# Mixture-of-experts dispatch on one core: the counts of group 5 placed ahead of the last solve's join, and the routing of group 7 placed ahead of the remaining shared expert

**Profile.** The page is one execution under the profiler, slowest core; times in us unless marked ns, Lnnn a source line. Parts: engine busy times, 40 slices in busy tenths (PEclk is TensorE's granted clock), DMA queues, the critical chain, the costliest instruction groups (busy, mean ns, idle before and its releaser), DMA issues. The chain is left out here.

```text
span 2790.2 us, 53680 instructions
## 1 busy us (share of the span) xinstructions
PE 2368.8 (85%) x19286; PEld 1818.1 (65%) x19286; DVE 2016.5 (72%) x4822; ACT 1293.0 (46%) x3118; POOL 842.1 (30%) x698
## 2 busy tenths in 40 slices
PE   7999998997648998888888888977586938899798
PEld 6777776885536777667676777756464826677454
DVE  4889884333368898888888888997754447895673
ACT  0444442121356777767676677763121314353232
POOL 2111100000122333333333333335873067540110
PEclk9999998998569999999999999988688978899799
DMA  4221001011402222222211112223312932110000
GB/s 156 74 75 30 14 8 50 23 29 64 130 21 50 54 54 54 54 55 54 49 45 49 48 50 51 50 73 97 87 30 84 320 106 75 47 40 1 27 21 27
DMA packets 274614, 169.24 MB, mean 61 GB/s; under 512 B 182863, under 2 KB 250590, under 8 KB 274000
## 3 DMA queue, kind: packets, MB, share of 16 engines
q1 hardware_dynamic: 248221, 140.55, 17.7%
q0 software_dynamic: 26112, 25.03, 3.4%
HBM read 99.49 MB, written 73.45 MB: 62 GB/s over the span
## 5 line engine op out<-in xcount | busy, mean ns | idle before, releaser
L1405 POOL TENSOR_TENSOR qd<-decay,qm 114x456 f32<-114x456 f32 x128 | 163.6, 1297 | 557.5 <-DVE qm L1604 469.9
L2358 PEld LDWEIGHTS d_ps<-d_xT,resid 128*128 128x128 f32 x1024 | 196.7, 193 | 46.1 <-issue 28.9
L2358 PE MATMUL d_ps<-d_xT,resid 128*128 128x228 f32 x1024 | 215.3, 362 | 12.3 <-DMA d_xT<-normed_t 12.3
L1585 DVE TENSOR_TENSOR ue<-ue,elim_tmp 128x30 f32<-128x30 f32 (+14 forms) x480 | 210.4, 438 | 16.8
L2983 POOL DMA_INDIRECT s_eo<-rows_y,slots_all x128 | 156.4, 1222 | 147.1 <-POOLq L2795 109.1
L1647 DVE SCALAR_TENSOR_TENSOR y_v<-raw,taps,y_v 128x228 f32<-128x228 f32 x384 | 163.6, 499 | 48.4 <-ACT y_v L2025 48.4
L1583 DVE TENSOR_TENSOR elim_tmp<-ue 128x30 f32<-128x30 f32 (+14 forms) x480 | 178.7, 372 | 25.7 <-issue 10.3
L1987 ACT ACTIVATE decay<-d_ps,gates 114x114 f32<-114x114 f32 x512 | 138.0, 362 | 85.0 <-DVE nt L1617 52.4
L1647 DVE SCALAR_TENSOR_TENSOR y_qk<-raw,taps,y_qk 128x228 f32<-128x228 f32 x384 | 144.9, 452 | 23.3 <-ACT y_qk L2025 23.3
L2334 PE MATMUL d_ps<-y_qk 64*114 64x228 f32 x512 | 74.0, 412 | 99.2 <-DVE nt L1617 60.5
L1998 ACT ACTIVATE gl<-upto,gates 114x114 f32<-114x114 f32 x512 | 156.1, 392 | 0.5 <-PE d_ps L2346 0.2
(11 more groups left out here) (371 smaller groups left out, 5665.0 us busy)
## 6 DMA issues: line engine op xcount, KB each, us to landing
rows_x<-zero_row SPq DMA_DIRECT2D x4, 2048.0 KB
ue<-blocks_n SPq DMA_DIRECT2D x16, 512.0 KB, 5.2
blocks_u<-ue SPq DMA_DIRECT2D x16, 512.0 KB, 2.8
blocks_v<-on SPq DMA_DIRECT2D x16, 512.0 KB, 2.9
e_x<-rows_x SPq DMA_DIRECT2D x32, 256.0 KB, 4.5
e_gu<-L_ffn_w_gate_up SPq DMA_DIRECT2D x32, 256.0 KB, 4.5
rows_y<-e_y SPq DMA_DIRECT2D x32, 256.0 KB, 3.6
blocks_n<-nt SPq DMA_DIRECT2D x96, 64.0 KB
```

Source lines behind the costliest of these rows:

```text
L1405: pool.tensor_tensor(qd[p.par][s][:, hs(u), :].rearrange("p (a o b) t -> p a o b t", o=2, b=2)[:, :, o], e[o][:, :, :].rearrange("p (a b) ...
L1585: step = dve.tensor_tensor(ue[:, 0:j, j + 1:], ue[:, 0:j, j + 1:], part, ALU.subtract)
L2358: last = pe.matmul(ps[:, f % 2, (t % 2) * W:(t % 2 + 1) * W], w_qkv[:, k, t * 128:(t + 1) * 128], xT[:, k, :], start=(k == 0), stop=(k == ...
```

**Timings so far.**

| what | value |
|---|---|
| time, median of 3 | 2786.33 us (2784.88 to 2786.79) |
| the profiled execution's own time | 2791.91 us |
| its span | 2790.2 us |
| busy share PE / DVE / ACT / POOL | 85% / 72% / 46% / 30% |
| granted TensorE clock, mean | 0.92 of full speed |
| granted clock at 2000 to 2050 / 2050 to 2100 / 2100 to 2140 us | 0.68 / 0.90 / 0.89 |
| POOL busy at 2000 to 2050 / 2050 to 2100 / 2100 to 2140 us | 34.83 / 40.03 / 18.58 us |
| last scatter begins | 2131.78 us |
| last addition of the shared expert begins | 2127.00 us |
| first load of the next stage | 2138.86 us |

**Reference program.**

```python
h = h + _L0_attn_ref(_layernorm(h), ...)      # delta rule, solved in blocks
h = h + _L0_ffn_ref(_layernorm(h), ...)
h = h + _L1_attn_ref(_layernorm(h), ...)
h = h + _L1_ffn_ref(_layernorm(h), ...)

# _L0_ffn_ref
logits = x @ gate_w.T
topk_w, topk_idx = jax.lax.top_k(softmax(logits), 4)
topk_w = topk_w / jnp.sum(topk_w, axis=-1, keepdims=True)
...
counts = segment_sum(ones_like(e_s), e_s, num_segments=32)
pos = arange(t * 4) - (cumsum(counts) - counts)[e_s]     # row within its expert
slot = minimum(pos, 256)
buf = zeros((32, 257, h)).at[e_s, slot].set(x[t_s])      # the dispatch
gu = einsum('ech,ehi->eci', buf[:, :256], w_gate_up)
expert_out = einsum('eci,eih->ech', _silu_and_mul(gu), w_down)
...                                                      # gathered back, times topk_w
shared = _silu_and_mul(x @ shared_w_gate_up) @ shared_w_down
return routed + shared
```

**Modification.** No instruction is added or removed; the order of calls changes in two engines' lists. On TensorE `counts(5)` moves from behind the second half's `join`, `value` and `inverse` to ahead of them. At the very end, `gate_logits(7)` moves ahead of `gate_up(3)` and `counts(7)` ahead of `down(2)`. On VectorE the steps of group 7 move up by one to two places each among the steps of the shared expert. The other lists, those of ScalarE, GpSimd and the DMA queue, stay as they are.

```diff
@@ VectorE, last_turns @@
                     add_shared(0)
                     statistics(7)
                     shared(2)
+                    normalise(7)
                     add_shared(1)
-                    normalise(7)
+                    choose(7)
                     shared(3)
+                    place(7)
                     add_shared(2)
-                    choose(7)
+                    share(7)
                     shared(4)
                     add_shared(3)
-                    place(7)
-                    share(7)
                     for g in range(5, GROUPS):
                         shared(g)
                         add_shared(g - 1)
@@ TensorE, last_turns @@
                     gate_logits(5)
                     outputs(r, 0)
                     outputs(r, 1)
+                    counts(5)
                     join(r, 2, False)
                     join(r, 3, False)
                     value(r, 2, False)
                     value(r, 3, False)
                     inverse(r, 2)
                     inverse(r, 3)
-                    counts(5)
                     substitute(r, 0, 2)
@@ TensorE, last_turns @@
                     gate_up(2)
                     down(1)
                     turn(7)
+                    gate_logits(7)
                     gate_up(3)
+                    counts(7)
                     down(2)
-                    gate_logits(7)
                     gate_up(4)
                     down(3)
-                    counts(7)
                     gate_up(5)
                     down(4)
```

**Estimate beforehand.** GpSimd's back-to-back scatters were taken to bound the end of the dispatch, idling 10.05 us before group 7. Group 7's 4.5 us gain less 0.5 us for group 5's counts gave 4.0 us, to 2782.3 us, range 2778.0 to 2787.0.

**Outcome.** About level: a run takes 0.19% less time than it did.

| what | before | after |
|---|---|---|
| median of 20 runs each, taken together | 2791.86 us (2784.55 to 2795.72) | 2785.36 us (2780.05 to 2792.24) |
| ratio | | 0.9981, 95% interval 0.9974 to 0.9988 |
| the profiled execution's span | 2790.2 us | 2787.4 us |
| GpSimd's idle time before group 7 | 10.05 us | 6.00 us |
| last scatter begins | 2131.78 us | 2128.35 us |

The change is a small gain: 0.19%, or 5.3 us of 2791.86 (3.4 to 7.3 by the interval). The means of the 20 runs, 2791.15 and 2785.89 us, lie that far apart; the two medians lie 6.5 us apart. Single executions of one kernel lie 11 to 12 us apart, so one pair of times says nothing here. The two profiled spans differ by 2.8 us.

The account below looks back on a forecast made before the run.

Parts of the forecast that it names:

- That the gain would reach the end whole: End of the dispatch: 4.5 us gained for group 7's slots, below GpSimd's 10.05 us idle, all reaches the stage's end.
- The size for group 7: Group 7: logits at about 2091, ended near 2093, slots ready near 2105 instead of 2109.5 us; 4.5 us gained.
- The counts of group 5: Group 5: counts about 5 us earlier gain nothing; moved into the solve's chain they may delay it by about 0.5 us.
- The sum: Whole kernel: 4.5 - 0.5 = 4.0 us gained, to 2782.3 us.
- the chances: Whole kernel: faster by over 0.2% 0.22, within 0.2% 0.71, slower 0.07.
- The way to the other side: Counts' delay and half-speed TensorE on logits and gate-up eat the gain, next stage's products slower: about 2789 us; no separate chance.

**Why the prediction was right, and where it was off.**

**The main cause.** The time falls by 0.19% (ratio 0.9981, 0.9974 to 0.9988; 5.3 us, with 3.4 to 7.3 by the interval) because the slots of the last routing group, group 7, are ready sooner: its gate logits and its counts now go ahead of products of the shared expert that they stood behind. This accounts for 3.4 to 4 us of it; the rest stays open. GpSimd's idle time ahead of that group's scatters shrinks from 10.05 to 6.00 us. A fixed point for comparing traces are the gate powers, the delta rule's last work on GpSimd, ahead of the moved calls of group 7. With group 7's calls moved alone the idle time shrinks to 6.33 us, and the stretch from the gate powers to the next stage from 86.94 to 83.24 us; with both halves that is 82.97 us. Leaving four scatters out of the kernel before (5.7 us of GpSimd) made that stretch 5.87 us shorter, so the scatters were the limit and their start was worth its full time.

**That the gain would reach the end whole.** The prediction took everything under the idle time of 10.05 us as gain. The slots came 3.48 us sooner and the next stage 3.44 us, so this held, but with almost no room left. It had weighed only GpSimd's idle time and not what the same reordering does to the shared expert. That work's last addition moved from 2127.00 to 2134.16 us. The gate-up product of group 4 started 3.53 us later, the down product of group 3 then had to wait for an addition that now stands behind placing (the wait is 2.63 us), and two down products ran at a low clock, 3.64 and 3.07 us instead of 1.89 and 1.95. The last addition ends 0.57 us ahead of the next stage. In the changed kernel with four scatters left out, the stage became only 0.43 us shorter, where the kernel before gave 5.87. A longer step forward for the scatters would have been lost to it. That all of the gain still reached the end was luck: nothing in the prediction had made sure of it.

**The size for group 7.** The prediction had logits at 2091 us, slots at 2105 and 4.5 us gained. Measured were 2090.61 us, slots at 2106.05 and 3.48 us, 4.0 with the 0.53 us later start of the gate powers taken out. The terms that were mis-sized are the two products of TensorE that ran at a low clock (granted 0.53 and 0.61). The logits took 3.18 us, where 1.69 had been measured before and an end near 2093 us was assumed; VectorE read them at 2093.83. The gate-up product behind them took about 5.3 us (2093.60 to 2098.88), more than the 3.3 to 4.8 us allowed; with group 7 moved alone it took 5.40. The counts took back a part: 0.44 us, from 2098.72 to 2099.16, where about 1 us was allowed. The order was as told: placing stood behind the second product of the shared expert's group 3, which waited for the down product.

**The counts of group 5.** The prediction said that this half gains nothing, since the memset that waits for the join still stands ahead of placing and GpSimd's powers wait for the mean squares. The trace agrees: placing follows the memset at once (2038.17 and 2038.68 us), where before it waited 3.01 us more for the counts; group 5's scatters start 2.1 us sooner and the wait for the mean squares grows from 0.41 to 3.07 us. With this move alone the ratio was 1.0003 (0.9992 to 1.0014) and the idle time before group 7 stayed at 9.74 us. Its cost was put at 0.5 us. From the moment when TensorE is free for the counts or the join to the gate powers it took 16.72 us before, 17.46 in the changed kernel and 17.02 with the counts alone, but also 17.07 with the counts in the old place and group 7 moved. The last value and the 17.46 each hold a group of products that ran slower than its like in the other traces; without them 0.3 us are left, which the repeated runs cannot show.

**The sum.** 4.0 us were forecast, against 5.3 us (3.4 to 7.3) by the repeated runs and 2.8 us between the two profiled spans. The forecast time of 2782.3 us was counted from 2786.33, the median of three runs, where 20 runs have a median of 2791.86: the starting point was 5.5 us too low, more than the whole effect. From 2791.86 the same gain leads to 2787.9, above the upper end of the range, 2787.0. That the measured 2785.36 lies inside it is in part luck, as the gain between the medians was 6.5 us. The ratio lies at the edge of the 0.2% that the chances spoke of, and its interval reaches to both sides of it. The traces account for 3.44 us at the start of the next stage, of which 0.6 us are lost there again, in this pair of executions, to a later second block of rows. What makes the repeated runs' middle 5.3 us rather than 3 to 4 stays open; 3.44 us lies just inside the lower end of the interval. With group 7 alone the ratio was 0.9990 (0.9980 to 1.0001), which does not tell the two apart either.

**The way to the other side.** The prediction feared a half-speed stretch on the logits and the gate-up product. It came: the granted clock at 2085 to 2100 us is 0.77 instead of 0.89, and 0.53 over the logits alone. It cost 1.5 us on the logits and about 0.5 us on the gate-up product (5.3 us against 4.78), and left most of the gain standing.

The Trainium skill, Perfetto Trace Analysis, section What "DMA-bound" means, lists an issuing engine whose track is solid with DMA slices, and says that such a window is descriptor generation and not data movement. The trace agrees so far: GpSimd shows a slice of 1.12 us every 1.42 us, while the DMA engines are busy to 8% at 2080 to 2110 us. That the slices are descriptor generation no run here shows.

**What to carry to other kernels.**

When one engine issues a long row of equal transfers in order, read where it idles between groups: an earlier input is worth its time only at the last idle stretch from which the engine runs through to the stage's end, and an earlier group before a wait that stays only lengthens that wait. When a list is reordered in favour of the critical work, follow the work that was pushed back to its new end as well; here it moved by 7.16 us, 2.87 of them from products that fell into a slow stretch of TensorE, and took up nearly all the room. An effect of some 4 us in 2790, with executions 11 us apart, is read between two fixed points of the trace near the change, and not from spans.

**What the runs showed of the hardware.**

TensorE's clock depended on where in this mixed stage a product stood. Timeline of TensorE in the kernel before:

```profile
2089.45 1.19 PE L2580 MATMUL d_ps<-ident,nt 114*128 114x114 f32 x8 [3.59 <-DVE nt L1144]
...
2098.31 3.31 PE L2605 MATMUL d_ps<-ue,raw 128*128 128x456 f32 x8
```

In the kernel before, the gate-up product that began at 2090.44 us, behind an idle stretch of 3.59 us and a group of transposes of 1.19 us, took 4.78 us at a granted clock of 0.66; its like at 2098.31, with TensorE busy ahead of it, took 3.31 at 1.00. The sixteen small logits products at 2096.78 took 1.69 us, also at 1.00. In the changed kernel these stand at 2090.61, behind idle stretches of 2.13 and 1.01 us, and took 3.18 us at 0.53, 1.88 times as long, close to the 2 between the levels of 1.2 and 2.4 GHz. Putting the critical products ahead of the bulk ones put them into the slow stretch that the bulk ones had borne. It was no accident of one execution: the logits took 3.07 to 3.30 us in all three traces with group 7 moved, and 1.69 in all three without. The down product of group 3, behind an idle stretch of 2.63 us, took 3.52 to 3.64 us in the three and 1.89 in the others, where nothing held it up. The last down product took 2.92 to 3.23 us against 1.95, though the idle stretch just ahead of it was 2.08 us in all six, so the stretch just ahead does not decide it alone.

The Trainium skill, TensorE: Matmul & The Clock Gate, section What's actually happening, says that the default is the throttled state at 1.2 GHz and that activity releases it to 2.4 GHz. The two durations of the logits agree with it.
